# Cross-attention of a decoder rebuilt: one 32-partition strip per head, one-head score products, two-head maxima, two rings of PSUM banks

## The chip, the cores and the metric

The kernel runs on one core of a Trainium2 chip. The metric is device time in microseconds (us), from one launch. Engines: PE is TensorE (products; PEld is its weight loads), DVE is VectorE, ACT is ScalarE, POOL is GpSimd, SP is SyncE, which here only issues DMAs. PSUM has eight banks of 512 fp32 columns on 128 partitions; products are written there, and DVE and ACT read them from there.

## The reference, cut to what matters

A decoder layer over 16 batches of 256 tokens of 128 features, in three stages: a state-space block (`_L0_attn_ref`), the cross-attention below, and a top-1 mixture of eight experts. Only the attention is changed. The context has 1601 keys of 64 features in each batch; there are 16 heads of 8 features.

```python
qh = (q @ Wq + bq).reshape(B, LQ, HEADS, D_K).transpose(0, 2, 1, 3)
kh = (k @ Wk + bk).reshape(B, LKV, HEADS, D_K).transpose(0, 2, 1, 3)
vh = (v @ Wv + bv).reshape(B, LKV, HEADS, D_K).transpose(0, 2, 1, 3)
scores = jnp.einsum('bhqd,bhkd->bhqk', qh, kh) * scale
attn = jax.nn.softmax(scores, axis=-1)
out = jnp.einsum('bhqk,bhkd->bhqd', attn, vh)
return concat @ Wo + bo
```

## The kernel before

Three stages follow one another; the attention (`attention_stage`) takes from 517 to 2212 us of the profile. It loops over 16 batches, and every engine has its own unrolled body for one batch, with hand-placed semaphores.

**Groups and stack.** The 16 heads are four groups of four. Keys and queries are split into two parts of reduced precision (high and low), so that one product over 24 rows per head (8 high by high, 8 high by low, 8 low by high) gives nearly full precision. For a group, `stack` holds 96 rows: three blocks of 32 (four heads of 8 rows each), 1601 key columns and 256 query columns. SP fills it by four DMAs in each group (`fill_stack`, L1060 to L1063). The four heads lie in the same 96 rows, so POOL spreads the queries (`spread_q`, L1149): `qblk` has a copy of the queries for each head, with zeros in the rows of the other heads.

**Maxima.** The softmax needs the maximum over the keys of each query and head. A unit (`unit`, L1263) is one product with queries on the output partitions: 96 rows, 128 queries as weights, 400 key columns; DVE takes its maximum (`reduce_max`, L1419). There are 32 units in a group, 128 in a batch: 4 heads, 2 tiles of queries, 4 quarters of the keys. At the end of a group the eight columns of maxima are negated (L1422), transposed by PE (round "max", L1240), copied to `negT` (L1432) and moved by a DMA (`fill_row`, L1068) into row 96 of `qblk`, beside a row of ones in `stack`. Units run ahead of the scores by 41 (`AHEAD`).

**Scores.** A step is one tile of 128 keys (13 tiles, the last with 65 keys) of one group; 52 steps in a batch. In it PE does two score products (L1297: 97 rows, 128 keys as weights, 512 columns for two heads and 256 queries), ACT takes the exponential of each (L1371, `pT`), and PE multiplies the weights by the values (`attend`, L1275). `attend` has one product for each head into its own 32 output partitions; as these are full fp32 the trace shows two instructions for each, eight in a step.

**Order.** PE's body in a step is score, unit, score, unit, `attend` of the step before, further units (`units_at`, 2 or 3 in a step), and one of 26 rounds (`ROUNDS`): transposes and products that prepare the next batch (ctx, x, q, k, v), the "max" rounds, and the ends of the attention (norm, concat, out, turn, logit). All rounds go through one bank, `ps_x`. The scores have three banks, the units three, `attend` one of two halves (`ps_o`).

**SP's queue** in one batch: row of group 1, keys of the batch after next, row 2, fills 0 and 1 of the next batch, row 3, fill 2, row 4, fill 3. Each fill waits until the scores of that group are done; fill 0 also for the split of the keys by POOL (`split`, L1142 and L1145).

Of the kernel before, what the change touches and what calls it, by code (L numbers as in the profile page):

```python
# [897 lines left out]
def in_turn(eng, pairs, pair):  # L898
# [5 lines left out]
    for j in range(pairs - 3, pairs):  # L904
# [8 lines left out]
HG, G4 = 4, H // 4  # L913
STEPS = G4 * KT
UNITS = 32
BUNITS = G4 * UNITS
AHEAD = UNITS + 9

QUARTER = [(0, 400), (400, 400), (800, 400), (LK - 402, 402)]
KCH = [(c * 512, min(512, LK - c * 512)) for c in range(4)]  # L920
SR = 3 * 32


FIRST_ROUNDS = ([("ctx", c) for c in range(4)] + [("x", 0)] + [("k", c) for c in range(4)] + [("q", 0)]
                + [("v", c) for c in range(4)] + [("max", 0)])
ROUNDS = {1: ("norm", 3), 3: ("concat", 0), 5: ("out", 0), 6: ("x", 0), 7: ("q", 0), 8: ("ctx", 0), 9: ("ctx", 1),
          10: ("max", 1), 11: ("ctx", 2), 12: ("ctx", 3), 14: ("k", 0), 15: ("k", 1), 16: ("norm", 0), 17: ("k", 2),
          18: ("k", 3), 20: ("v", 0), 21: ("v", 1), 23: ("max", 2), 24: ("v", 2), 25: ("v", 3), 28: ("norm", 1), 33: ("turn", 0), 38: ("logit", 0),
          36: ("max", 3), 41: ("norm", 2), 49: ("max", 4)}
ORDER = [ROUNDS[s] for s in sorted(ROUNDS)]  # L930


def first_round(kind, n):

    return FIRST_ROUNDS.index((kind, n)) + 1


def round_of(b, kind, n):

    return b * len(ORDER) + len(FIRST_ROUNDS) + ORDER.index((kind, n)) + 1  # L940

STEP_COST, SUMS_COST = 1024, 1280
ROUND_COST = {"ctx": 512, "x": 256, "k": 512, "q": 112, "v": 1024, "max": 64, "norm": 512, "concat": 256, "out": 768,
              "turn": 256, "logit": 128}
COST = [STEP_COST + (SUMS_COST if s else 0) + (ROUND_COST[ROUNDS[s][0]] if s in ROUNDS else 0) for s in range(STEPS)]


def units_at(s):  # L950

    return [AHEAD + v for v in range(BUNITS * sum(COST[:s]) // sum(COST), BUNITS * sum(COST[:s + 1]) // sum(COST))]


def attention_stage(nc, a, X, ident, pre):
# [3 lines left out]
    with ExitStack() as ctx:  # L959
# [3 lines left out]
        def pb(name, shape):  # L963
# [21 lines left out]
        qblk = sb("qblk", [P, G4, HG, L], F32R)  # L985
        own = sb("own", [SR, HG, 1])
# [3 lines left out]
        pT = sb("pT", [P, 2, HG, L])  # L990
        mx = sb("mx", [P, 2, 2 * HG, 4])
# [16 lines left out]
        ps_s = pb("ps_s", [P, 3, 2, L])  # L1008
        ps_m = pb("ps_m", [P, 3, 512])
        ps_o = pb("ps_o", [P, 2, L])  # L1010
        ps_x = pb("ps_x", [P, 512])

        names = ("w_in w_split keys2_ready first_split zero_done small_done set_done own_done scores exps pv "
                 "units reduced neg_ready bank_full bank_free row_in "
                 "xs_ready parts_ready qblk_ready v_ready keys_in o_copied o_rec ln_steps lnv_done r_ready").split()
# [3 lines left out]
        N_W = 10  # L1019

        CREDIT = 2
        CREDIT3 = 3
        LN_STEPS, END_AT = 10, 6
        HALVES = 2 * STEPS

        def released(b, per_batch, n):


            return b * per_batch + n - 3 + 1 + CREDIT3 + (1 if n < 2 else 0)

        def bank_of(kind, rounds, b):

            return ps_o[:, :, :].rearrange("p t l -> p (t l)") if b is None and kind != "max" and rounds % 2 == 0 else ps_x

        def m_buf(w):

            return (w - AHEAD + BUNITS) % BUNITS % 3

        @block.sync
        def _(sp):  # L1040
# [15 lines left out]
            def fill_stack(n, g):  # L1056

                stack_w = stack[:, :, :].bitcast(F32)
                rows = slice(32 * g, 32 * g + 32)
# [5 lines left out]
            def fill_row(rounds, g):  # L1065

                sp.wait_ge(S["bank_free"], rounds)
                sp.dma_start(qblk[SR:SR + 1, g, :, :].rearrange("o h l -> o (h l)").bitcast(F32), negT[:, :].bitcast(F32)).then_inc(S["row_in"], 16)  # L1068
# [4 lines left out]
            sp.wait_ge(S["parts_ready"], 4)  # L1073
            for g in range(G4):
                fill_stack(0, g)
            fill_row(first_round("max", 0), 0)

            with sp.Fori(0, NB) as b:
                fill_row_at = lambda k: fill_row(round_of(b, "max", k), k % G4)
# [4 lines left out]
                sp.wait_ge(S["parts_ready"], b * 4 + 8)  # L1084
                fill_stack(b + 1, 0)
                sp.wait_ge(S["scores"], b * HALVES + 4 * KT)
                fill_stack(b + 1, 1)
                fill_row_at(3)
                sp.wait_ge(S["scores"], b * HALVES + 6 * KT)
                fill_stack(b + 1, 2)  # L1090
                fill_row_at(4)
                sp.wait_ge(S["scores"], b * HALVES + 8 * KT)
                fill_stack(b + 1, 3)
            for g in range(G4):
                sp.wait_ge(stack_in[g], 64 * (NB + 1))
            sp.wait_ge(S["row_in"], 16 * (G4 * NB + 1))
# [3 lines left out]
        def _(pool):  # L1100
            pool.memset(own[:, :, :], 0.0).then_inc(S["own_done"], 1)
            pool.wait_ge(S["own_done"], 1)
            for part in range(3):
                v = own[32 * part:32 * part + 32, :, 0]
                pool.affine_select(out=v, in_=v, compare_op=ALU.is_gt, fill=1.0, base=0,
                                   pattern=[[DK, HG]], channel_multiplier=-1).then_inc(S["own_done"], 1)
                pool.wait_ge(S["own_done"], 2 + 2 * part)
                pool.affine_select(out=v, in_=v, compare_op=ALU.is_gt, fill=0.0, base=DK,
                                   pattern=[[DK, HG]], channel_multiplier=-1).then_inc(S["own_done"], 1)
                pool.wait_ge(S["own_done"], 3 + 2 * part)  # L1110
# [37 lines left out]
            def spread_q(g, count):  # L1148
                pool.tensor_tensor(out=qblk[0:SR, g, :, :], in0=stack[0:SR, g, LK:].bitcast(F32).unsqueeze(1).to_broadcast([SR, HG, L]),  # L1149
                                   in1=own[:, :, :].to_broadcast([SR, HG, L]), op=ALU.mult).then_inc(S["qblk_ready"], 1)  # L1150
                pool.wait_ge(S["qblk_ready"], count)

# [13 lines left out]
            pool.wait_ge(S["bank_free"], first_round("v", 3))  # L1166
            for g in range(G4):
                pool.wait_ge(stack_in[g], 64)
                spread_q(g, g + 1)
                spread_v(g, KT * (g + 1))  # L1170
            with pool.Fori(0, NB) as b:
                pool.wait_ge(S["bank_full"], b * len(ORDER) + len(FIRST_ROUNDS))
                copy_x((b + 1) % NB, b * 2 + 2)
                split_keys(b + 1)
                for g in range(G4):
                    pool.wait_ge(stack_in[g], b * 64 + 64)
                pool.wait_ge(S["bank_free"], round_of(b, "k", 3))
                split(b * 4 + 4)
                pool.wait_ge(S["bank_free"], round_of(b, "v", 3))
                for g in range(G4):  # L1180
                    if g == 1:

                        pool.wait_ge(S["bank_full"], round_of(b, "x", 0))
                        pool.wait_ge(S["ln_steps"], b * LN_STEPS + LN_STEPS)
                        copy_x(b - 1, b * 2 + 3)
                    pool.wait_ge(stack_in[g], b * 64 + 128)
                    pool.wait_ge(S["scores"], b * HALVES + 2 * KT * (g + 1))
                    spread_q(g, b * 4 + g + 5)
                    pool.wait_ge(S["pv"], b * STEPS + KT * (g + 1) + CREDIT)
# [3 lines left out]
        def _(pe):  # L1193
# [3 lines left out]
            pe.sem_inc(S["pv"], CREDIT)  # L1197

            def bank_round(kind, n, rounds, b):

                bank = bank_of(kind, rounds, b)
                if b is not None or kind == "max":
                    pe.wait_ge(S["bank_free"], rounds - 1)
                elif rounds > 2:
                    pe.wait_ge(S["bank_free"], rounds - 2)
# [14 lines left out]
                elif kind == "logit":  # L1220
                    for t in range(2):
                        last = pe.matmul(bank[:, E * t:E * t + E], xf[:, P * t:P * t + P], pre.wr[:, :], start=True, stop=True)
                elif kind == "k":
                    if b is None and n == 0:
                        pe.wait_ge(S["w_split"], 2)
                    k0, w = KCH[n]
# [3 lines left out]
                elif kind == "q":  # L1230
# [676 lines left out]
```

## Time and profile before

| | |
|---|---|
| median of 3 runs | 2525.22 us (2522.79 to 2525.99) |
| span of the profiled execution | 2521.0 us |
| PE busy | 2120.5 us, 84% of the span |
| DVE, ACT, POOL busy | 1815.1, 1349.8, 861.8 us |
| one batch of the attention (14 loop turns, 669.42 to 2099.81 us) | 102.17 us |
| mean granted PE clock | 0.898 of full |

The profile covers one execution. Its span runs from the first to the last instruction and is 4.2 us under the median of the runs, which also holds what lies around it. In the rows further down, a number after `x` counts instructions; a merged row of the timeline has its start, its length, the engine and the line; "idle before" is the time in which the engine did nothing just ahead of these instructions, with what ended it. The ends of matmuls are modelled, so starts are what the text counts by.

### The profile page before, as it was taken

The numbers are of one execution on the slowest core, as the hardware profiler recorded it, in microseconds if no ns is written. First come the engines' busy times: TensorE is split into PE (matmuls) and PEld (weight loads), VectorE is DVE, ScalarE is ACT, GpSimd is POOL, SyncE is SP. The second block draws the span as 40 slices with busy tenths as digits, with TensorE's granted clock in tenths as the row PEclk, the third lists the DMA queues.
The fourth block names the chain that finished last, engine by engine and source line by source line (L and its number), as shares of the span: only waits on it lengthen the run. The fifth ranks groups of instructions, "written<-read, shape, count | busy, mean of one in ns | idle before, by whom it ended". The sixth has DMA issues, their size and how long they took to land. (4 is left out here: it accounts for less than half of the span.)

```text
span 2521.0 us, 48769 instructions
## 1 busy us (share of the span) xinstructions
PE 2120.5 (84%) x13790; PEld 1307.9 (52%) x13791; DVE 1815.1 (72%) x3584; ACT 1349.8 (54%) x2624; POOL 861.8 (34%) x1296
## 2 busy tenths in 40 slices
PE   3666667569999999999999999999999999908991
PEld 2554545445555555555555655555555555505661
DVE  6999999967777677766777767667676677741225
ACT  3544454416666666666666666666666666602331
POOL 4555555642332332323223323233232322350004
PEclk8878777759999999999999999999999999957995
DMA  7000000031120211111112112021111111220112
GB/s 146 1 1 0 0 0 1 1 65 31 25 42 20 47 31 31 35 27 39 38 24 47 31 24 42 20 47 31 31 35 29 38 38 23 47 63 27 29 29 72
DMA packets 93277, 82.22 MB, mean 33 GB/s; under 512 B 61349, under 2 KB 83502, under 8 KB 93102
## 3 DMA queue, kind: packets, MB, share of 16 engines
q1 hardware_dynamic: 91054, 75.35, 13.8%
q0 software_dynamic: 2048, 4.20, 0.6%
q8 instruction: 152, 2.49, 0.4%
q14 instruction: 23, 0.19, 0.0%
HBM read 21.37 MB, written 9.31 MB: 12 GB/s over the span
## 5 line engine op out<-in xcount | busy, mean ns | idle before, releaser
L1419 DVE TENSOR_REDUCE mx<-ps_m 128x1 f32<-128x400 f32 (+1 forms) x2089 | 1115.1, 570 | 437.0 <-PE ps_m L1263 419.1
L1371 ACT ACTIVATE pT<-ps_s 128x512 f32<-128x512 f32 (+1 forms) x1664 | 904.3, 594 | 407.4 <-PE ps_s L1297 400.7
L1263 PE MATMUL ps_m<-stack,qblk 96*128 96x400 f32 (+1 forms) x2089 | 784.7, 379 | 3.7 <-issue 3.7
L1297 PE MATMUL ps_s<-qblk,stack 97*128 97x512 f32 (+1 forms) x1664 | 735.2, 444 | 48.4 <-issue 48.4
L1275 PE MATMUL ps_o<-pT,V 128*32 128x256 f32 x6656 | 540.9, 397 | 0.0
L1263 PEld LDWEIGHTS ps_m<-stack,qblk 96*128 96x128 f32 x2089 | 410.8, 197 | 185.4 <-DVE mx L1419 173.4
L1297 PEld LDWEIGHTS ps_s<-qblk,stack 97*128 97x128 f32 (+1 forms) x1664 | 321.8, 193 | 203.2 <-ACT pT L1371 105.4
L1149 POOL TENSOR_TENSOR qblk<-stack,own 96x1024 fp32r<-96x1024 f32 x68 | 128.9, 1895 | 661.7 <-DMA stack<-parts 399.4
L1275 PEld LDWEIGHTS ps_o<-pT,V 128*32 128x32 f32 x6656 | 132.1, 109 | 266.9 <-issue 250.4
L1142 POOL TENSOR_TENSOR parts<-kq,unit_col 128x1601 fp32r<-128x1601 f32 (+1 forms) x32 | 55.4, 1732 | 466.4 <-ACT kq L1334 465.2
L294 POOL TENSOR_TENSOR dB<-du,b_sb 128x1024 f32<-128x1024 f32 x56 | 173.1, 3091 | 73.5 <-ACT b_sb L492 64.8
L1159 POOL TENSOR_TENSOR V<-vn,bv 128x32 f32<-128x32 f32 (+1 forms) x884 | 188.7, 253 | 10.6 <-POOL qblk L1149 9.9
L365 PE MATMUL ps_y<-hC,ident 128*128 128x256 f32 x512 | 167.9, 490 | 11.0 <-DVE y L694 5.8
L772 DVE TENSOR_TENSOR_SCAN h<-dA,dB 128x1024 f32<-128x1024 f32 x64 | 172.1, 2689 | 0.8 <-ACT dA L499 0.7
L365 PEld LDWEIGHTS ps_y<-hC,ident 128*128 128x128 f32 x512 | 125.6, 255 | 39.3 <-DVE y L694 7.4
L304 POOL TENSOR_TENSOR hC<-h,c_sb 128x1024 f32<-128x1024 f32 x32 | 85.3, 2665 | 145.6 <-DVE h L772 94.2
L358 PE MATMUL ps_c<-bc,pick 128*128 128x256 f32 x256 | 53.5, 340 | 88.3 <-DVE hC L781 79.3
L499 ACT ACTIVATE dA<-delta,a_neg 128x255 f32<-128x255 f32 x256 | 108.5, 498 | 19.2 <-DVE h L772 13.5
L1843 DVE TENSOR_TENSOR act_<-sg,e_ps_h 128x512 f32<-128x512 f32 x39 | 26.8, 688 | 110.9 <-ACT sg L1741 110.9
L1642 POOL DMA_INDIRECT Y<-y_slots,slot x32 | 31.1, 970 | 205.9 <-DMA y_slots<-yt 196.4
L358 PEld LDWEIGHTS ps_c<-bc,pick 128*128 128x128 f32 x256 | 42.3, 230 | 98.7 <-DVE hC L781 88.4
L492 ACT ACTIVATE b_sb<-ps_b 128x1024 f32<-128x1024 f32 x64 | 64.9, 1014 | 49.6 <-PE ps_b L358 49.6
(283 smaller groups left out, 2082.1 us busy)
## 6 DMA issues: line engine op xcount, KB each, us to landing
stack<-parts SPq DMA_DIRECT2D x136, 232.1 KB, 3.5
stack<-parts SPq DMA_DIRECT2D x68, 200.1 KB, 2.7
keys<-in_ctx_dram SPq DMA_DIRECT2D x18, 384.0 KB
w<-in_L_ffn_w_dram SPq DMA_DIRECT2D x8, 512.0 KB, 6.7
xt<-x_slots SPq DMA_DIRECT2D x42, 64.0 KB, 1.8
x_slots<-zero SPq DMA_DIRECT2D x4, 624.0 KB, 11.1
y_slots<-yt SPq DMA_DIRECT2D x39, 64.0 KB, 1.6
stack<-parts SPq DMA_DIRECT2D x68, 32.0 KB, 2.7
```

The source lines that it names most:

```text
L294: pool.tensor_tensor(out=dB[:, c % 2, :, :], in0=du[:, :].unsqueeze(1).to_broadcast([P, CH, L]), in1=b_sb[:, c % 2, :, :], op=ALU.mult).th ...
L358: last = pe.matmul(ps[:, n, :], pick[:, c * CH + n, :], bc[:, par, s, :], start=True, stop=True)
L365: last = pe.matmul(ps_y[:, 0:L], ident[:, :], hC[:, hc_buf(c), n, :], start=(c == 0 and n == 0), stop=(c == NCH - 1 and n == CH - 1))
L499: last = act.activation(dA[:, c % 2, n, 1:], delta[:, 1:], ACT.Exp, scale=a_neg[:, k:k + 1])
L772: dve.tensor_tensor_scan(flat(h[:, c % 2, :, :]), flat(dA[:, c % 2, :, :]), flat(dB[:, c % 2, :, :]), 0.0, ALU.mult, ALU.add).then_inc(S[" ...
L1149: pool.tensor_tensor(out=qblk[0:SR, g, :, :], in0=stack[0:SR, g, LK:].bitcast(F32).unsqueeze(1).to_broadcast([SR, HG, L]), in1=own[:, :, : ...
L1159: pool.tensor_tensor(out=V[0:p, t, heads, 0:DK], in0=vn[0:p, t, cols].rearrange("p (h d) -> p h d", d=DK), in1=b_v[0:p], op=ALU.add).then_ ...
L1263: pe.matmul(ps_m[:, m_buf(w), 0:cols], qblk[0:SR, g, head, P * tile:P * tile + P], stack[0:SR, g, k0:k0 + cols], start=True, stop=True).th ...
L1275: last = pe.matmul(ps_o[32 * h:32 * h + 32, g % 2, :], V[0:r, kt, HG * g + h, :], pT[0:r, s % 2, h, :], start=(kt == 0), stop=(kt == KT - 1))
L1297: pe.matmul(ps_s[0:r, half % 3, :, :], stack[0:SR + 1, g, P * kt:P * kt + r], qblk[0:SR + 1, g, 2 * i:2 * i + 2, :], start=True, stop=True ...
L1371: act.activation(pT[0:r, s % 2, 2 * i:2 * i + 2, :], ps_s[0:r, half % 3, :, :], ACT.Exp, scale=DK ** -0.5).then_inc(S["exps"], 1)
L1419: dve.reduce_max(mx[:, par, u // 4, quarter:quarter + 1], ps_m[:, m_buf(w), 0:QUARTER[quarter][1]], AX.X).then_inc(S["reduced"], 1)
```

## The change

It replaces the layout of `stack` and what follows from it.

- **Strips.** Head h of a group owns the partitions 32h to 32h+31 of `stack`: 24 rows of its three parts, and row 24 for the ones (keys) and the negated maximum (queries). `qblk`, `own` and `spread_q` are gone. A fill has 16 DMAs of 8 rows where it had 4 of 32; the row of maxima has 2 DMAs into the four strips where it had 1.
- **Scores.** A beat is one head and two tiles of keys: two products of 25 rows and 256 columns with different weights, from and to the same strip, into one bank. A group has 28 beats (7 pairs of tiles, the last with a single tile, by 4 heads), a batch 112. ACT takes the exponential of 512 columns (256 in the last pair).
- **Maxima.** A duo is two products of 24 rows and 400 columns, for two heads in neighbouring strips, into two banks; one `tensor_reduce` takes both maxima. There are 64 duos in a batch, at the odd beats and at two even ones of a group. They run 23 ahead.
- **Values.** `attend` is as before, 52 times in a batch, after the scores of the beats with h = 2 and h = 0. `ps_o` is one bank.
- **Rings.** Scores and ACT's rounds share a ring of three banks, duos and DVE's rounds a ring of two pairs of banks. The 26 rounds are the same, at new places. ACT's exponential at h = 0 waits for the `attend` of two pairs before, which PE issues in the same beat.

```diff
-                sp.dma_start(stack_w[0:32, g, 0:LK], k_hi[rows, :].bitcast(F32)).then_inc(stack_in[g], 16)
-                sp.dma_start(stack_w[0:32, g, LK:], q_hi[rows, :].bitcast(F32)).then_inc(stack_in[g], 16)
-                sp.dma_start(stack_w[32:64, g, :], parts[rows, 0:LK + L].bitcast(F32)).then_inc(stack_in[g], 16)
-                sp.dma_start(stack_w[64:96, g, :], parts[rows, LK + L:].bitcast(F32)).then_inc(stack_in[g], 16)
+                for part, src, c0 in ((0, k_hi, 0), (0, q_hi, LK), (1, parts[:, 0:LK + L], 0), (2, parts[:, LK + L:], 0)):
+                    for h in range(HG):
+                        rows, to = DK * (HG * g + h), 32 * h + DK * part
+                        sp.dma_start(stack[to:to + DK, g, c0:c0 + src.shape[1]].bitcast(F32),
+                                     src[rows:rows + DK, :].bitcast(F32)).then_inc(stack_in[g], 16)
...
-                pe.matmul(ps_m[:, m_buf(w), 0:cols], qblk[0:SR, g, head, P * tile:P * tile + P], stack[0:SR, g, k0:k0 + cols],
-                          start=True, stop=True).then_inc(S["units"], 1)
+                g, d = w // DUOS % G4, w % DUOS
+                half, tile, quarter = 1 - d % 2, d // 2 % 2, d // 4
+                for i in range(2):
+                    rows = slice(32 * (2 * half + i), 32 * (2 * half + i) + KROWS)
+                    last = pe.matmul(ps_m[:, M_RING.bank(b, ("duo", w)), i, 0:cols], stack[rows, g, LK + P * tile:LK + P * tile + P],
+                                     stack[rows, g, k0:k0 + cols], start=True, stop=True)
+                last.then_inc(S["m_full"], 1)
...
-                        pe.matmul(ps_s[0:r, half % 3, :, :], stack[0:SR + 1, g, P * kt:P * kt + r],
-                                  qblk[0:SR + 1, g, 2 * i:2 * i + 2, :], start=True, stop=True).then_inc(S["scores"], 1)
+                rows = slice(32 * h, 32 * h + KROWS + 1)
+                for i, kt in enumerate(range(2 * p, min(2 * p + 2, KT))):
+                    r = P if kt < KT - 1 else KR
+                    last = pe.matmul(ps_s[0:r, S_RING.bank(b, ("exp", beat)), L * i:L * i + L], stack[rows, g, P * kt:P * kt + r],
+                                     stack[rows, g, LK:], start=True, stop=True)
...
+DUO_BEATS = [j for j in range(GBEATS) if j % 2 or j in (10, 24)]
+ROUNDS = {5: ("norm", 3), 8: ("concat", 0), 12: ("out", 0), 13: ("x", 0), 15: ("q", 0), 18: ("ctx", 0), 21: ("ctx", 1),
+          23: ("ctx", 2), 25: ("ctx", 3), 29: ("k", 0), 31: ("k", 1), 33: ("k", 2), 35: ("norm", 0), 36: ("k", 3),
+          38: ("v", 0), 40: ("v", 1), 42: ("v", 2), 43: ("v", 3), 63: ("norm", 1), 70: ("turn", 0), 80: ("logit", 0),
+          91: ("norm", 2)} | {GBEATS * g + MAX_AT: ("max", g + 1) for g in range(G4)}
...
+                for beat in range(BEATS):
+                    g, p, h = beat // GBEATS, beat % GBEATS // HG, beat % HG
+                    score(b, beat)
+                    for w in duos_at(beat):
+                        duo(w, b)
+                    if h == 2 and p:
+                        attend(b, g, 2 * p - 2)
...
+                    if beat in ROUNDS:
+                        kind, n = ROUNDS[beat]
+                        release(kind, n, b)
+                        product(kind, n, b)
```

At the start DVE clears the whole of `stack` (7,428 columns) and `pT` (4,096) to ones in place of four rows of 1,601 columns, ACT's first copy and SP's first fill wait for that, and SP issues all four fills before the first row of maxima.

## Rows read from the trace of the kernel before

**Rows 1.** The page: PE's busy share in 40 slices of the span

```profile
PE   3666667569999999999999999999999999908991
```

**Rows 2.** Busy time in a stretch: 14 turns of the batch loop

```profile
669.42:2099.81 1430.39, 1385.18 (x10129) 798.37 (x10122) 1029.12 (x2269) 911.70 (x1764) 434.63 (x924) 0.97 0.16 34
```

**Rows 3.** Groups of instructions in these 14 turns, shapes kept apart

```profile
L1419 DVE TENSOR_REDUCE mx<-ps_m 128x1 f32<-128x400 f32 x1345 | 735.8, 570 | 297.8 <-PE ps_m L1263 283.2
L1371 ACT ACTIVATE pT<-ps_s 128x512 f32<-128x512 f32 x1344 | 731.2, 595 | 324.6 <-PE ps_s L1297 318.8
...
L1263 PEld LDWEIGHTS ps_m<-stack,qblk 96*128 96x128 f32 x1792 | 349.2, 195 | 151.6 <-DVE mx L1419 144.6 <-issue 0.8
```

**Rows 4.** Timeline of one step without a round (last batch)

```profile
2199.43 0.16 PEld L1275 LDWEIGHTS ps_o<-pT,V 128*32 128x32 f32 x8 [0.32 <-issue]
2199.43 0.64 PE L1275 MATMUL ps_o<-pT,V 128*32 128x256 f32 x8
2200.00 0.13 PEld L1297 LDWEIGHTS ps_s<-qblk,stack 97*65 97x65 f32 x1 [0.41 <-ACT pT L1371]
2200.00 0.45 PE L1297 MATMUL ps_s<-qblk,stack 97*65 97x512 f32 x1
...
2200.29 0.35 PE L1263 MATMUL ps_m<-stack,qblk 96*128 96x400 f32 x1
...
2200.48 0.40 PE L1297 MATMUL ps_s<-qblk,stack 97*65 97x512 f32 x1
...
2200.72 0.35 PE L1263 MATMUL ps_m<-stack,qblk 96*128 96x402 f32 x1
...
2201.00 0.64 PE L1275 MATMUL ps_o<-pT,V 128*32 128x256 f32 x8
2201.57 0.45 PE L1263 MATMUL ps_m<-stack,qblk 96*128 96x400 f32 x1
```

**Rows 5.** Timeline of the expert stage: a 2-row product between 128-row ones

```profile
2401.05 0.39 PE L1685 MATMUL e_ps_h<-w,x_hi 128*128 x1
...
2401.37 0.49 PE L1682 MATMUL e_ps_h<-b,two 2*128 x1
...
2401.79 0.50 PE L1685 MATMUL e_ps_h<-w_hi,x_hi 128*128 x1
2402.12 0.39 PE L1685 MATMUL e_ps_h<-w_hi,x_lo 128*128 x1
...
2402.36 0.39 PE L1685 MATMUL e_ps_h<-w,x_hi 128*128 x1
```

**Rows 6.** Timeline: four 256-column products; four weight loads under 128-column products

```profile
317.18 0.75 PE L358 MATMUL ps_c<-bc,pick 128*128 128x256 f32 x4 [3.64 <-DVE hC L781]
...
2403.37 0.52 PEld L1705 LDWEIGHTS e_ps_y<-w,aT 128*128 128x128 f32 x4
```

**Rows 7.** Timeline at the end of a loop turn: first score of the next

```profile
2001.01 0.79 PE L1297 MATMUL ps_s<-qblk,stack 97*128 97x512 f32 x1 [3.23 <-issue]
```

**Rows 8.** The tile stack, 1000 to 1500 us: the first DMA's issue (ns, min/median/max) and landing

```profile
L1060 SPq DMA_DIRECT2D stack<-parts x20: 507/522/572, 1028.3 to 1484.1; - x20
...
DMA to landing us min/median/max: 2.2/3.2/3.7
```

**Rows 9.** Timeline of the stage's start, up to the first score

```profile
519.14 5.61 DVE L1388 MEMSET V<- 128x6656 f32 x1 [1.36 <-issue]
...
527.63 1.39 DVE L1398 MEMSET stack<- 1x1601 f32 x1 [0.37 <-issue]
...
533.11 0.60 ACT L1329 ACTIVATE ctxT<-ps_x 128x512 fp32r<-128x512 f32 x1 [14.17 <-PE ps_x L1211]
...
542.50 0.60 SPq L1060 DMA_DIRECT2D stack<-parts  x1
...
550.75 15.51 DVE L1419 TENSOR_REDUCE mx<-ps_m 128x1 f32<-128x400 f32 x32 [8.27 <-PE ps_m L1263]
...
570.42 0.63 PE L1297 MATMUL ps_s<-qblk,stack 97*128 97x512 f32 x1
```

More of the change, by code:

```diff
@@ L926 @@
[L926 to L935, printed above, removed]
@@ L938, in round_of @@
[L938 to L952, printed above, removed]
+BY_ACT = ("ctx", "x", "k", "q", "v", "concat", "turn")
@@ new lines, with duos_at @@
+END_AT = 13
+def duos_at(beat):
+    g, j = beat // GBEATS, beat % GBEATS
+    return [AHEAD + DUOS * g + DUO_BEATS.index(j)] if j in DUO_BEATS else []
+S_SLOTS, M_SLOTS = [], []
+for _beat in range(BEATS):
+    S_SLOTS.append(("exp", _beat))
+    M_SLOTS.extend(("duo", w) for w in duos_at(_beat))
+    if _beat in ROUNDS:
+        (S_SLOTS if ROUNDS[_beat][0] in BY_ACT else M_SLOTS).append(ROUNDS[_beat])
+S_BATCH, M_BATCH = len(S_SLOTS), len(M_SLOTS)
+S_FIRST = FIRST_ROUNDS
+M_FIRST = [("duo", w) for w in range(DUOS + 1)] + [("max", 0)] + [("duo", w) for w in range(DUOS + 1, AHEAD)]
@@ L1019, in attention_stage, with pv_done, o_done, exps_done @@
         N_W = 10
[L1021 to L1037, printed above, removed]
+        LN_STEPS = 10
+        FILL = 16 * 16
+        def pv_done(b, g, kt):
+            return b * STEPS + KT * g + kt + 4
+        def o_done(b, g):
+            return b * G4 + g + 2
+        def exps_done(b, g, p):
+            return S_RING.done(b, ("exp", GBEATS * g + HG * p + HG - 1))
         @block.sync
@@ L1196, in _, with product @@
             pe.wait_ge(pre.sems["router_in"], 16)
[L1197 to L1205, printed above, removed]
+            def product(kind, n, b):
+                ring = S_RING if kind in BY_ACT else M_RING
+                tail = isinstance(b, int)
+                if ring is S_RING:
+                    bank = ps_s[:, 0 if tail else ring.bank(b, (kind, n)), :]
+                    full = S["s_full"]
+                else:
+                    bank = ps_m[:, 0 if tail else ring.bank(b, (kind, n)), 0, :]
+                    full = S["m_full"]
                 if kind == "ctx":
@@ L1276, in attend @@
                                      start=(kt == 0), stop=(kt == KT - 1))
                 last.then_inc(S["pv"], 1)
[L1279 to L1280 removed]
+            for kind, n in FIRST_ROUNDS:
+                release(kind, n, None)
+                product(kind, n, None)
             pe.wait_ge(S["set_done"], 1)
[L1282 to L1285 removed]
@@ L1309, in _ @@
-            for kind, n in ORDER[:3]:
-                bank_round(kind, n, round_of(NB, kind, n), NB)
+            for kind, n in M_FIRST:
+                if kind == "duo":
+                    duo(n, None)
+                else:
+                    release(kind, n, None)
+                    product(kind, n, None)
+            pe.wait_ge(S["v_ready"], 4 * KT)
+            for h in range(HG):
+                last = pe.matmul(ps_o[32 * h:32 * h + 32, 0:L], V[:, 0, h, :], pT[:, 0, 0, h, :], start=True, stop=False)
@@ L1312, in _ @@
+            attend(NB - 1, G4 - 1, KT - 2)
+            attend(NB - 1, G4 - 1, KT - 1)
+            pe.wait_ge(S["m_free"], len(M_FIRST) + NB * M_BATCH)
+            product("norm", 3, NB)
+            pe.wait_ge(S["s_free"], len(S_FIRST) + NB * S_BATCH)
+            product("concat", 0, NB)
+            product("out", 0, NB)
         @block.scalar
```

327 lines of the change are left out of this document (170 added, 157 removed).

## The prediction

> **What bounds the kernel now.** The page's slices [rows 1] come first: from slice 10 to 35, which are the attention's batch loop, PE is 90% busy or more. The stretch of 14 loop turns [rows 2] gives 1430.39 / 14 = 102.17 us a batch with PE 97% busy (1385.18), DVE 72%, ACT 64%, and a granted clock of 0.97. A busy PE may still be waiting, so the groups [rows 3] come next: DVE idles 298 us mostly for the units' products and ACT 325 us for the scores, while the weight loads of the units idle 145 us "for DVE". The timeline of a step [rows 4] tells whether that last wait is real. `attend` starts at 2199.43 and the next load at 2200.00, 0.41 of idle time put down to ACT; the same 0.57 stands between 2201.00 and 2201.57, where another kind of product follows. So it is PE's own turn-round and not a wait. PE bounds the loop, by its stream and by what it loses at each `attend`.
>
> The terms, by starts in [rows 4]: a 512-column score with its followers takes 0.29 behind an exposed load and 0.24 otherwise; a 400-column unit 0.19 (2200.29 to 2200.48; 0.18 in the sums); unit to `attend` 0.28; `attend` to the next load 0.57. A step with two units takes 1.57. 52 of them and 24 further units at 0.18 are 86.0 us; the loop's branch costs 3.2 us [rows 7]; the other 13 us of 102.2 are the 26 rounds and waits.
>
> **The change part by part, for one batch.**
> 1. Maxima. Before, 128 units by 0.18 = 23.0 us. After, 64 duos of two products in different strips. Whether two row strips run at the same time no row shows; `attend` does it with column strips: eight products of 256 columns in 0.64 us [rows 4], where one alone takes about 0.12 from start to start ((0.75 - 0.39) / 3, [rows 6]) and these are two-pass ones. Bounds: 0.18 a duo (full overlap) to 0.36 (none). I take 0.19, from the nearest row, `attend`: 12.2 us. Gain 10.8.
> 2. Scores. Columns stay: 104 by 0.24 = 25.0 us; now 208 products by 0.12 = 25.0 [rows 6]. The doubled weight loads stay under products as long as loads start 0.11 apart ((0.52 - 0.19) / 3, [rows 6]). Gain 0.
> 3. Overlap of duo and score. They lie in the same tiling and mostly in other strips. By the diff, `half` is 0 at beats 1, 5, 9 of a group, so the duo there shares strip 1 with its own score but none with the next beat's, and hides under that; from beat 11 to 24 it shares none with its own score and starts with that one's second product. Gain 0.12 by 32 duos and 0.17 by 28, less 8 with a round in between: 3.8 + 3.4 = 7.2 us. Bounds: 0 to 7.2; I take 7.2, as 1 rests on the same row.
> 4. `attend`: 52 before and after; its turn-rounds stay. 0.
> 5. Rounds. They use all 128 rows, so between strip products each is now a change of tiling. The only such change in the trace is the 2-row product [rows 5]: 0.32 into it against 0.24 between equals (+0.08), 0.42 out of it (0.10 for the exposed load, 0.10 for the end of the product before, 0.21 for the columns), and then 0.33 against 0.24 as the next load is exposed too. A change costs 0.09 at the least and 0.20 with the load. 17 rounds stand behind a duo (two changes, of which the old order had paid one load), 9 behind an `attend` (one further change): 17 by 0.29 + 9 by 0.15 = 6.3 us of loss; bounds 4 and 9.
> 6. Waits. DVE: 64 reductions of at most 2 by 0.48 (the spacing in [rows 9], 15.51 / 32) are 62 us, under 71 now [rows 3]; the duo ring of two is freed in time, but "max" is only two beats behind the last duo of its group and its neg reduction, some 0.3 us by 4. ACT: 96 by 0.54 and 16 shorter ones, some 3 us over 56 now; at the change of a group four beats have no `attend` between them and ACT (0.54 a beat) sets the pace for about 0.3 us by 4. With the ACT rounds I take 4 us of loss; bounds 1 and 8.
> 7. POOL's `spread_q` goes; nobody on PE waited for it. 0. SP issues 64 fills of 8 rows for 16 of 32: at 0.51 to 0.57 us each [rows 8] 9 us a group. The tightest is fill 0: row 2 is issued behind beat 45, then 16 issues and 3.2 us of landing, 13.5 us in all; the first duo that reads it is in beat 71, 26 beats or some 17 us later. 0.
> 8. The loop's branch stays: 0.
>
> Sum: -10.8 - 7.2 + 6.3 + 4 = -7.7 us, in 16 batches -123 us. **Start:** clearing takes 11,524 columns at 5.61 / 6,656 = 9.7 us for four times 1.63 now, and ACT's first copy (533.11) waits for it to about 537.6 [rows 9], 4 us later. SP's first fill moves from 542.50 to about 546; it then issues 64, 32 to 38 us, and the first row of maxima lands some 4 us behind them: first score at 582 for 570.4 now. +12 us, bounds 6 and 17. **End:** SP's last fill lands 12 us behind the last score, about where the stage ended before: +1. Total -110 us: the span goes from 2521.0 to 2411. The median of the runs is 4.2 above the span, so 2415 us.
>
> **A rule of the skill.** What carries the change, row strips at the same time, has no row here. The Trainium skill (TensorE: Matmul & The Clock Gate, Part 3) says products in different row strips run together, about 4 ns apart, and gives 3.07 times for four strips of 512 columns, short of four. By the first figure a duo takes the 0.19 of term 1; by the second, as an estimate, 0.36 / (2 by 3.07 / 4) = 0.235, which would add 0.045 by 1024 = 46 us.
>
> **The rivals.**
> - *Weight loads of different strips go one after the other* (the other side). A pair of beats has six loads; at 0.11 apart and 0.19 for the first, the last ends at 0.74 and its product at 0.85, where term 3 needs about 0.60. +0.25 by 52 by 16 = +208: 2623 us, slower. It decides from a spacing of about 0.08. For it: the spacing of 0.11 is one load's full time for 128 columns. Against: the eight loads of `attend`, into four column strips, take 0.16 together [rows 4], though these have 32 columns each.
> - *Duos overlap only in part*: half a load's 0.11 stays exposed in each, +0.055 by 1024 = +56: 2471. The skill's second figure, above, comes near this.
> - *Duo and score do not overlap*, for instance as PE takes up a load only behind the product ahead of it: term 3 is 0, +115: 2530, no change.
> - *Row strips never overlap*: +115 and 0.17 by 1024 = 174: 2704, slower.
> - *Fills or rows of maxima come late*: 16 issues at 0.8 rather than 0.55 make the chain of term 7 as long as its cover; up to 4 us a batch, +64: 2479.
> - *More than forecast*: rounds and waits at their lower bounds (-5.3 a batch) and the start at its own: 2324; half of it, 2370, is as likely.
>
> **How the numbers follow.** About 0.2% (5 us) is what a measurement of this kernel can tell from no change. Chances: forecast 0.42, partly overlapping duos 0.10, no overlap of duo and score 0.12, serial loads 0.12, no strips at all 0.04, late fills 0.10, more than forecast 0.10. Faster by over 0.2%: 0.42 + 0.10 + 0.10 + 0.10, and 0.05 of the 0.12, which lies on the line: 0.77. Slower: 0.16 and 0.04 of that 0.12: 0.20. Same: 0.03. The range holds forecast, the two middle rivals and most of the first edge: 2350 to 2530.
>
> **What would show it.** Right: a batch of some 94.5 us; the two duo products less than 0.02 us apart; 0.12 from a score's second product to a duo in the middle of a group gone; rounds preceded by 0.1 to 0.2 of idle loads; PE still over 90% busy, DVE and ACT idle for its products; the first score near 582. Wrong: duo products 0.11 or 0.18 apart (serial loads, no strips); score waiting for ACT as the longest wait (the ring or `pT` too short); a duo or a score waiting for a DMA (late fills); a clock under 0.97 in the loop. Should the two products of a duo start together and the batch still take 102 us, my account of what PE loses outside the columns is wrong.

## The result, and the profile of the changed kernel

The changed kernel takes 3220.81 us (3219.08 to 3221.32), the kernel before 2525.40 beside it: a ratio of 1.2755, with a 95% interval of 1.2737 to 1.2773. The forecast was 2415, faster; the time lies 691 us above the upper end of its range.

The page shows PE as busy as before [rows 1], and a second line of it the clock. Its digits are the granted clock of TensorE in tenths of full speed, in 40 slices of the span.

```profile
span 3218.9 us, 49740 instructions
PE   3666663799999999999999999999999999991993
PEclk8777776555555555555555555555555555555896
```

Of the columns of busy time, the third number from the right in a row of windows is the granted clock. The stretches here are: two from the start of the attention, the second up to its first score, its first batch, 15 turns of the batch loop, the end of the stage and the first experts, and what follows.

```profile
540.00:551.00 11.00, 7.58 (x39) 6.17 (x39) 4.15 (x10) 6.48 (x14) 2.08 (x10) 0.79 0.10 14
551.00:595.00 44.00, 16.28 (x55) 6.55 (x55) 21.23 (x25) 0.00 (x0) 13.40 (x48) 0.51 0.41 62
595.00:735.50 140.50, 138.24 (x820) 69.94 (x824) 66.34 (x97) 69.14 (x133) 16.08 (x44) 0.50 0.12 19
735.50:2892.80 2157.30, 2098.41 (x12409) 1055.68 (x12409) 1023.76 (x1471) 1048.33 (x2011) 349.90 (x930) 0.50 0.15 24
2892.80:3002.00 109.20, 36.72 (x111) 21.32 (x108) 34.71 (x78) 8.94 (x21) 38.53 (x48) 0.50 0.19 51
3002.00:3040.00 38.00, 38.00 (x185) 25.34 (x183) 10.75 (x26) 11.18 (x25) 0.00 (x0) 1.00 0.10 28
```

A batch takes 2157.30 / 15 = 143.8 us for 102.17 [rows 2], and it takes them at a granted clock of 0.50, which is 1.2 GHz, where it was 0.97 before, so nearly always 2.4 GHz. In the second of these stretches PE waits for the fills and the clock falls from 0.79 to 0.51; in the third it is 98% busy and the clock does not come back, for 16 batches. It is at 1.00 from 3002 us on, when the experts' products have run for a while. The Trainium skill (TensorE: Matmul & The Clock Gate, Part 1) says that the gate is set by how busy the PE has been. Busy time as the profile records it can't be what that means here: the loop is 97% busy at 0.50.

The groups in the loop, shapes kept apart, answer to [rows 3]:

```profile
L1428 ACT ACTIVATE pT<-ps_s 128x512 f32<-128x512 f32 x1440 | 829.3, 598 | 799.5 <-PE ps_s L1307 393.8 <-PE ps_o L1320 390.9
L1475 DVE TENSOR_REDUCE mx<-ps_m 128x2 f32<-128x800 f32 x721 | 707.5, 992 | 875.7 <-PE ps_m L1294 871.1
```

ACT needs 598 ns for 512 columns where it needed 595, and DVE 992 for a duo where two units took 570 each. Both now stand idle half the time, and nearly always for products of PE. Only PE became slow. A pair of beats in the timeline, in answer to [rows 4] (in a merged row the length covers all its instructions):

```profile
1100.81 0.58 PE L1307 MATMUL ps_s<-stack 25*128 25x256 f32 x1
1100.81 0.70 PE L1294 MATMUL ps_m<-stack 24*128 24x400 f32 x2
1101.18 0.75 PE L1307 MATMUL ps_s<-stack 25*128 25x256 f32 x3
1101.87 1.08 PE L1320 MATMUL ps_o<-pT,V 128*32 128x256 f32 x8
1102.88 0.58 PE L1307 MATMUL ps_s<-stack 25*128 25x256 f32 x1
```

The tile `stack` from 1000 to 1500 us gives the length of one such weight load and product (ns, least/median/most), and of one issue of a fill; the last line is that of the duo's loads at 1100.81:

```profile
L1294 PEld LDWEIGHTS ps_m<-stack x444: 280/283/331, 1001.0 to 1498.7; 24*128 24x128 f32 x148
L1294 PE MATMUL ps_m<-stack x444: 529/696/702, 1001.0 to 1498.9; 24*128 24x400 f32 x111, 24*128 24x402 f32 x37
L1091 SPq DMA_DIRECT2D stack<-parts x216: 624/625/1272, 999.8 to 1465.8; - x108
...
1100.81 0.28 PEld L1294 LDWEIGHTS ps_m<-stack 24*128 24x128 f32 x2
```

So the strips do what was asked of them: the score starts together with the duo (both at 1100.81), and the two products of the duo take 0.70 us together, where one by itself is 0.696 long. Their two weight loads take 0.28 together, as one does by itself (0.283). A pair of beats takes 1101.87 - 1100.81 = 1.06 us, at half the clock. `attend` shows the price: 1102.88 - 1101.87 = 1.01 from its start to the next product, for 0.57 in [rows 4], although nothing in it was changed. The Trainium skill (TensorE: Matmul & The Clock Gate, Part 3) says that products in different row strips start about 4 ns apart; this trace agrees, with a difference under 10 ns.

The start, in answer to [rows 9]:

```profile
547.89 8.62 SPq L1091 DMA_DIRECT2D stack<-parts  x12
...
563.40 0.71 PE L1294 MATMUL ps_m<-stack 24*128 24x400 f32 x4 [15.33 <-DMA stack<-parts]
...
591.25 1.08 SPq L1098 DMA_DIRECT2D stack<-negT  x2
595.45 0.78 PE L1307 MATMUL ps_s<-stack 25*128 25x256 f32 x2 [9.46 <-DMA stack<-negT]
```

The first score comes at 595.45 for 570.42. SP issues its 64 fills from 547.89 to 591.25, 0.68 us apart, and the row of maxima stands behind them.

### The profile page after: what moved, and what is told of

The parts are those of the page before. It is cut to its first block and busy times, and to the rows that moved or that the text cites. A ratio compares the mean times of both kernels' runs of the same rounds, so it can differ in the third digit from the quotient of the medians.

```text
span 3218.9 us, 49740 instructions
## 1 busy us (share of the span) xinstructions
PE 2772.6 (86%) x15483; PEld 1516.7 (47%) x15484; DVE 1734.2 (54%) x2540; ACT 1425.9 (44%) x2753; POOL 729.3 (23%) x1221
## 5 line engine op out<-in xcount | busy, mean ns | idle before, releaser
L1475 DVE TENSOR_REDUCE mx<-ps_m 128x2 f32<-128x800 f32 (+1 forms) x1047 | 1020.7, 992 | 1195.2 <-PE ps_m L1294 1188.5
L1428 ACT ACTIVATE pT<-ps_s 128x512 f32<-128x512 f32 (+1 forms) x1792 | 977.0, 567 | 1038.2 <-PE ps_o L1320 521.2
L1307 PE MATMUL ps_s<-stack 25*128 25x256 f32 (+1 forms) x3328 | 985.0, 479 | 51.9 <-issue 31.8
L1307 PEld LDWEIGHTS ps_s<-stack 25*128 25x128 f32 (+1 forms) x3328 | 638.2, 302 | 755.0 <-ACT pT L1428 570.6
L1320 PE MATMUL ps_o<-pT,V 128*32 128x256 f32 (+1 forms) x6672 | 901.7, 635 | 0.0
L1294 PE MATMUL ps_m<-stack 24*128 24x400 f32 (+1 forms) x2094 | 767.6, 647 | 21.2 <-DMA stack<-parts 15.3
L1294 PEld LDWEIGHTS ps_m<-stack 24*128 24x128 f32 x2094 | 377.3, 296 | 29.5 <-issue 16.1
L1320 PEld LDWEIGHTS ps_o<-pT,V 128*32 128x32 f32 (+1 forms) x6672 | 167.9, 140 | 216.3 <-issue 141.7
L365 PE MATMUL ps_y<-hC,ident 128*128 128x256 f32 x512 | 169.4, 494 | 10.4 <-DVE y L694 5.7
L1255 PEld LDWEIGHTS ps_s<-w_kv,ctxT 128*128 128x128 f32 (+1 forms) x442 | 93.1, 311 | 42.8 <-ACT pT L1428 38.9
L1255 PE MATMUL ps_s<-w_kv,ctxT 128*128 128x128 f32 (+1 forms) x442 | 105.3, 408 | 0.0
```

The source lines that it names most:

```text
L365: last = pe.matmul(ps_y[:, 0:L], ident[:, :], hC[:, hc_buf(c), n, :], start=(c == 0 and n == 0), stop=(c == NCH - 1 and n == CH - 1))
L1255: last = pe.matmul(bank[0:r, P * i:P * i + P], ctxT[:, P * t:P * t + r], w_kv[:, 1, part, :], start=(part == 0), stop=(part == 1))
L1294: last = pe.matmul(ps_m[:, M_RING.bank(b, ("duo", w)), i, 0:cols], stack[rows, g, LK + P * tile:LK + P * tile + P], stack[rows, g, k0:k0 + ...
L1307: last = pe.matmul(ps_s[0:r, S_RING.bank(b, ("exp", beat)), L * i:L * i + L], stack[rows, g, P * kt:P * kt + r], stack[rows, g, LK:], star ...
L1320: last = pe.matmul(ps_o[32 * h:32 * h + 32, 0:L], V[0:r, kt, HG * g + h, :], pT[0:r, (KPAIRS * g + kt // 2) % 2, kt % 2, h, :], start=(kt ...
L1428: act.activation(pT[0:r, (KPAIRS * g + p) % 2, 0:nk, h, :], ps_s[0:r, S_RING.bank(b, ("exp", beat)), 0:L * nk].rearrange("p (k l) -> p k l ...
```

## The experiments

The theory after this profile: products over few rows don't hold the clock up, however densely they run. The first rival: it is the order (its pauses for tiling changes, the duos' waits, the long wait at the start) or the overlap of products that the chip answers with a lower clock. Kernels 1 to 4 tell these apart, and the first three of them have the old order. For all ten kernels below, the kernel before took 2523.6 to 2524.5 us beside them.

**1. The old order with few rows.** Nothing of the change is in it. Only the rows of the products are fewer, so a part of each sum is left out.

```diff
-    pe.matmul(ps_m[:, m_buf(w), 0:cols], qblk[0:SR, g, head, ...], stack[0:SR, g, k0:k0 + cols],
+    pe.matmul(ps_m[:, m_buf(w), 0:cols], qblk[0:24, g, head, ...], stack[0:24, g, k0:k0 + cols],
...
-    pe.matmul(ps_s[0:r, half % 3, :, :], stack[0:SR + 1, g, ...], qblk[0:SR + 1, g, ...]
+    pe.matmul(ps_s[0:r, half % 3, :, :], stack[0:25, g, ...], qblk[0:25, g, ...]
```

> The kernel before, its order untouched, but the units read 24 and the scores 25 of their rows (so maxima and scores are incomplete: part of the contraction is left out). Nothing overlaps that did not before. Theory 'rows' (products of few rows do not keep the granted clock up): clock 0.5 in the loop, a step near the 3.15 us that it took in the start at the half clock, so about 189 us a batch and 3900 us in all. Rival 'strips' (the clock fell because products in several strips overlap, or because PE now pauses for ACT between bursts): clock 0.97, 2520 to 2600 us.

Measured: 3824.98 us, ratio 1.5163 (1.5136 to 1.5190), a batch of 183.7 us. The window from 1000 to 2000 us of this kernel, as later of others:

```profile
1000.00:2000.00 1000.00, 990.04 (x3944) 498.97 (x3943) 434.02 (x878) 391.03 (x684) 171.52 (x363) 0.50 0.09 19
```

The old order, with its units one after another in the same rows, runs at 0.50 as soon as its products have 24 and 25 rows. No two strips at once, no new wait and no late fill is needed for it.

**2. The same with 56 and 57 rows**, two strips' worth, in place of 24 and 25.

> The same with 56 and 57 rows. Theory 'rows': something between; either the full clock of 97 rows (2525 us) or the half clock of 24 (3900 us), which tells on which side half the array lies. Rival 'strips': 0.97, 2520 to 2600 us.

Measured: 3823.43 us, ratio 1.5153 (1.5127 to 1.5178).

```profile
1000.00:2000.00 1000.00, 990.33 (x3945) 499.86 (x3944) 434.23 (x878) 391.05 (x684) 171.54 (x363) 0.50 0.09 19
```

Twice the rows give nothing back.

**3. The old order with 72 and 73 rows.**

> The kernel before with units of 72 and scores of 73 rows (the third part of the operands' split loses its last rows and the row of maxima is left out). The runs at 24 and 56 rows both stood at the half clock, 3825 and 3823 us; 97 rows are at full. Theory 'the array's strips in use count': 73 rows occupy three of the four 32-row strips as 57 occupy two, and the clock is full or nearly so, 2525 us. Theory 'only what fills nearly all rows counts': half, 3820 us. The same 3820 is expected by a third, that products smaller than half the array are a class of their own, only if 73 falls in it, which it does not.

Measured: 3344.93 us, from 3285.12 to 3437.01. Here, and in two kernels below, the clock wanders within a run, so that the runs of one kernel differ by up to 5% and no ratio is given. The clock in 40 slices:

```profile
PEclk8877876558885555558655555555955555895896
```

Some batches run mostly at the high level, in 109 to 114 us, others at the low one, in 173.3. The kernel before has 96 and 97 rows in these products and 0.97 [rows 2]. Neither of the two times that were expected came out. What wanders shows in windows of the kernel before (the first two lines) and of this one (the next three), and in the first product of a loop turn of this one:

```profile
2000.80:2007.60 6.80, 6.59 (x26) 4.06 (x29) 3.06 (x7) 3.47 (x6) 5.15 (x15) 0.50 0.01 2
2007.60:2103.20 95.60, 92.59 (x702) 53.06 (x694) 70.47 (x156) 61.66 (x120) 25.89 (x52) 1.00 0.17 36
...
966.50:1512.60 546.10, 540.38 (x2281) 294.37 (x2279) 251.51 (x512) 224.09 (x399) 101.88 (x217) 0.50 0.09 19
1512.60:1594.50 81.90, 80.88 (x613) 46.41 (x609) 61.33 (x136) 54.21 (x105) 21.80 (x47) 1.00 0.18 37
1594.50:2318.20 723.70, 713.14 (x3007) 388.96 (x3007) 331.02 (x674) 295.25 (x525) 132.84 (x283) 0.50 0.09 19
...
1596.78 0.79 PE L1297 MATMUL ps_s<-qblk,stack 73*128 73x512 f32 x1 [3.30 <-issue]
```

The kernel before loses the clock as well, in the pause of a loop turn [rows 7], and has it back 6.8 us later, for the 95.6 us up to the next pause. With 72 and 73 rows the high level, once reached, also lasts to the pause of the turn, 81.9 us here; then the clock stays low for 723.7 us, over several turns. All six stretches at the high level in this trace's loop end at such a pause, the last one at the loop's end. So here few rows don't take the clock away in mid-batch: they seldom bring it back after a pause.

This run also settles what runs 1 and 2 leave open. They are not free of changes of tiling: from a unit to a round takes 0.63 us there and 0.50 in the low batches here, and from a round to a score some 0.35 for 0.07 to 0.09, so that a low batch is 183.7 us there and 173.3 here. With 72 and 73 rows none of this is paid, and the clock is at 0.50 for 546 and 724 us all the same.

In the kernel before, most of the weights or columns are zeros, since `qblk` has zeros in the rows of the other three heads; so the zeros in the data did not cost it the clock, while leaving rows out did.

**4. The new order with wide products.** Every duo and score product of the changed kernel takes all four strips, so no two run at the same time and rounds change no tiling.

```diff
-                    rows = slice(32 * (2 * half + i), 32 * (2 * half + i) + KROWS)
+                    rows = slice(0, 3 * 32 + KROWS)
...
-                rows = slice(32 * h, 32 * h + KROWS + 1)
+                rows = slice(0, 3 * 32 + KROWS + 1)
```

> The changed kernel, order and rings untouched, but every duo and score product reads 120 or 121 rows, over all strips (scores of four heads are summed, the row of maxima is written as zeros, the exponential's scale is a quarter: the output is not the reference's). Products no longer overlap. Theory 'rows': clock 0.97, and then about 18 us a batch more than my 94.5, so 108 to 115 us a batch, 2600 to 2750 us, far under 3221 although nothing overlaps. Rival 'strips/pauses of the new order': if the pauses are the cause the clock stays 0.5 and the time rises by some 500 us to about 3800.

Measured: 2609.63 us, ratio 1.0336 (1.0316 to 1.0356), a batch of 105.8 us.

```profile
1000.00:2000.00 1000.00, 959.22 (x7783) 640.44 (x7782) 641.30 (x931) 627.92 (x1263) 217.95 (x576) 0.95 0.20 32
...
551.30:599.10 47.80, 27.32 (x79) 14.63 (x79) 23.09 (x26) 1.67 (x3) 12.74 (x44) 0.50 0.36 56
599.10:698.10 99.00, 95.82 (x811) 63.98 (x803) 67.02 (x98) 64.97 (x132) 16.12 (x44) 1.00 0.18 29
```

Same instructions, same queues, same waits, with less of the overlap that the change was made for, and 611 us less. Its start has long waits too (15.19 and 5.82 us for DMAs), and its clock is low there as well; but it is at 1.00 from 599.10 us on, 4 us after the first score. The rival falls from both sides: the new order holds 0.95 with wide products, the old one 0.50 with narrow ones.

**5. More work of full rows in the changed kernel.** If the rows decide, then work that is added can make it faster. Each `attend` is issued two or three times over (the sum comes out in the same proportion, norm divides it out).

```diff
+                for again in range(2):
-                for h in range(HG):
-                    last = pe.matmul(ps_o[32 * h:32 * h + 32, 0:L], V[0:r, kt, HG * g + h, :], ...
+                    for h in range(HG):
+                        last = pe.matmul(ps_o[32 * h:32 * h + 32, 0:L], V[0:r, kt, HG * g + h, :], ...
```

> The changed kernel with each attend done twice into the same sums (numerator and denominator both double, nothing is left out). It adds 8 column-strip products of 128 rows per attend. Theory 'rows': work of 128 rows can bring the clock back; if this dose does, a batch is 94.5 + 52 by 0.43 = 117 us and the whole about 2800 us, faster than 3221 with more work. If the dose is too small: clock 0.5, 144 + 52 by 0.86 = 189 us a batch, 3940 us. Rival 'strips': 3940 us, whatever the dose.

Measured, with each issued two times: 3337.45 us (3268.41 to 3363.24). The clock wanders between its levels, so neither of the expected times came out. A batch of 117.9 us and one of 182.0 us in the same run:

```profile
912.30:1094.30 182.00, 177.53 (x1251) 88.57 (x1246) 68.59 (x99) 69.47 (x135) 23.34 (x62) 0.53 0.12 19
...
2873.10:2991.00 117.90, 112.96 (x1251) 61.48 (x1247) 67.85 (x99) 66.04 (x135) 23.35 (x62) 0.91 0.18 30
```

> The changed kernel with each attend done three times into the same sums (nothing is left out; the ratio cancels the factor). In the run with two, whole batches at the full clock took 117.9 us where others at the half clock took up to 182. Theory 'rows': three hold the clock at full throughout, a batch is 117.9 + 52 by 0.43 = 140 us, the whole about 3150 us: half as much again of value products, and less time than with two (3337 us) and than the changed kernel (3221). Rival 'the dose makes no difference, the clock in that run wandered by itself': 0.7 again and about 3800 us.

Measured, with each issued three times: 3122.25 us, ratio 1.2379 (1.2355 to 1.2402). With 104 `attend` more in each batch it is 99 us faster than the changed kernel. Its windows and its timeline:

```profile
1000.00:2000.00 1000.00, 963.68 (x12055) 531.09 (x12050) 497.57 (x718) 477.23 (x971) 170.81 (x452) 0.94 0.16 26
```

```profile
1801.42 1.50 PE L1321 MATMUL ps_o<-pT,V 128*32 128x256 f32 x24
1802.85 0.61 PE L1239 MATMUL ps_m<-wr,xf 128*128 128x8 f32 x4
```

This gives what the strips are worth at the high level, worked out rather than run. 24 instructions of `attend` take 1.50 us where 8 take 0.64 [rows 4], so a further `attend` costs 0.43. A usual batch of the tripled kernel takes 136.5 us at 0.95; less 104 by 0.43 it is 91.8. The fastest of the doubled one, 117.9 at 0.91, less 52 by 0.43, is 95.5. The shortest of the tripled one, 135.3 at 0.96 (its line stands with run 8), gives 90.6. So the figure falls as the clock rises, and at the 0.97 of before it is some 90 us. This is an estimate, without the waits that the added work may cover. The forecast had 94.5.

**6. Only the scores wide.** The duos stay in their strips, so every step between duo and score changes the tiling.

```diff
-                rows = slice(32 * h, 32 * h + KROWS + 1)
+                rows = slice(0, 3 * 32 + KROWS + 1)
```

> The changed kernel with the scores alone widened to 121 rows and the duos left in their strips (scores of four heads are summed, the row of maxima is zero, the exponential's scale a quarter: not the reference's output). Theory 'rows': this keeps 53,248 of the batch's narrow columns wide; whether that suffices is open. If the clock is full, a batch is 94.5 + 7.2 (no overlap with scores) + 64 by 0.3 for the two changes of tiling around each duo = 121 us, 2850 us in all; at the half clock about twice the stream, 3900 us. Rival 'strips that overlap bring the clock down': 0.5, 3900 us.

Measured: 3591.12 us (3500.06 to 3604.68), wandering. Two batches near the high level, and a batch of 185 us at the low one:

```profile
1411.36:1656.36 245.00, 240.20 (x1661) 129.14 (x1662) 137.30 (x197) 137.64 (x269) 46.88 (x124) 0.87 0.17 28
2000.00:2185.00 185.00, 183.87 (x834) 94.30 (x827) 69.33 (x98) 71.33 (x134) 23.43 (x62) 0.50 0.11 19
```

The first of the two takes 122.0 us, where the prices of the prediction's term 5 had given 121. But 121 was for 0.97, and these two ran at 0.87; going by 185 us at 0.50, they would take some 111 to 114 at 0.97. And half the columns in wide products did not keep the clock at the high level.

**7. A duo in one strip.** Both products of a duo come from the first of its two strips, one after the other, in the changed kernel (two of four heads get the maximum of their neighbour, which the softmax divides out).

```diff
-                    rows = slice(32 * (2 * half + i), 32 * (2 * half + i) + KROWS)
+                    rows = slice(64 * half, 64 * half + KROWS)
```

> The changed kernel with both products of a duo in the same strip (the maxima of two of the four heads are those of their neighbours). Clock 0.5 as before. Theory 'strips do overlap': the second product no longer runs beside the first, 400 columns at the half clock are 0.34, by 1024 duos = 350 us, less what then hides under a score: 3400 to 3570 us. Rival 'the strips' starts lie together in the trace, but the work does not': 3221 us.

Measured: 3383.49 us, ratio 1.3408 (1.3384 to 1.3431); a batch of 154.1 us at 0.50, 10.3 more than the changed kernel's, and the whole is 17 us under the least that was expected.

```profile
1803.50 0.58 PE L1307 MATMUL ps_s<-stack 25*128 25x256 f32 x1
1803.51 0.70 PE L1294 MATMUL ps_m<-stack 24*128 24x400 f32 x1
1803.51 0.79 PE L1307 MATMUL ps_s<-stack 25*128 25x256 f32 x3
1804.01 0.97 PE L1294 MATMUL ps_m<-stack 24*128 24x400 f32 x3
```

The second product of the duo no longer runs with the first (1804.01 for 1803.51), but scores of other strips still run beside it.

**8. The same with each `attend` tripled**, to have it at the high level, against the tripled kernel of 5.

> The changed kernel with three attends in a row (which held the clock up at 0.95, 3122 us) and both products of a duo in one strip (two of four heads get their neighbours' maxima). It prices the overlap at the full clock, which the half-clock pair could not: there one strip cost 10.4 us a batch. At the full clock the second product's 0.17 to 0.18 by 64, less what hides under scores: 5 to 11 us a batch, 3200 to 3300 us. If the overlap is worth nothing at the full clock: 3122.

Measured: 3163.91 us, ratio 1.2526 (1.2505 to 1.2547); a batch of 140.0 us.

```profile
1000.00:2000.00 1000.00, 970.16 (x11851) 535.96 (x11847) 488.12 (x697) 472.85 (x955) 163.49 (x434) 0.98 0.15 25
```

Undoing the strips within the duos costs 42 us, 2.6 a batch by the medians and 3.5 by the batches, under the range that was expected. But the clock is 0.98 here and 0.94 in its partner, which hides about half of it. Batches with the same clock show the price, two of the tripled kernel of 5 (the first two lines) against two of this one:

```profile
1529.74:1666.31 136.57, 131.78 (x1664) 72.92 (x1660) 68.35 (x99) 65.81 (x134) 23.37 (x62) 0.95 0.16 26
2353.58:2488.89 135.31, 130.78 (x1664) 72.44 (x1660) 68.34 (x99) 65.83 (x134) 23.37 (x62) 0.96 0.16 26
...
1258.83:1401.03 142.20, 138.50 (x1663) 76.14 (x1659) 68.44 (x99) 66.53 (x134) 23.35 (x62) 0.95 0.15 25
2241.21:2382.61 141.40, 137.52 (x1663) 75.78 (x1659) 68.44 (x99) 66.64 (x134) 23.35 (x62) 0.96 0.15 25
```

At 0.95 the strips within the duos are worth 5.6 us a batch, at 0.96 6.1: inside the 5 to 11 that were expected for a batch. Why the clock is higher here was not tested.

**9. The kernel before with `attend` in pairs.** If what surrounds an `attend` costs PE as much as read, the old kernel can have it more cheaply: 28 places in a batch in place of 52, with `pT` four steps deep.

```diff
-        pT = sb("pT", [P, 2, HG, L])
+        pT = sb("pT", [P, 4, HG, L])
...
-                    if s:
+                    if s and kt % 2 == 0:
+                        if kt:
+                            attend(b, g, kt - 2)
                         attend(b, (s - 1) // KT, (s - 1) % KT)
```

> The kernel before with the attends of two steps done together where both are of one group (28 places in a batch in place of 52; pT has four buffers in place of two; nothing is left out). My account of the old step: what PE loses around each attend beside its columns is 0.10 ahead, 0.10 behind and 0.10 for the next exposed load. If it holds, 24 by 0.30 by 16 = 115 us less: 2410 us. If the two rings of three banks are too short for PE's burst in the steps without an attend: between 2450 and 2525 us. If the turn-round is no real loss: 2525 us.

Measured: 2413.15 us (2412.0 to 2416.2), ratio 0.9565 (0.9548 to 0.9581), a batch of some 95.5 us. It is the fastest kernel of the study.

```profile
700.00:2000.00 1300.00, 1258.97 (x9871) 831.52 (x9869) 968.81 (x2200) 861.01 (x1716) 425.44 (x905) 0.97 0.17 36
```

```profile
1803.49 1.07 PE L1275 MATMUL ps_o<-pT,V 128*32 128x256 f32 x16
1804.49 0.27 PE L1240 MATMUL ps_x<-ident,neg 128*8 128x128 f32 x1
```

Sixteen instructions stand in one place, and the next product starts 1.00 after them rather than twice 0.57. 111.4 us less over 24 by 16 places is 0.29 for each; the clock stays 0.97.

## Why the prediction was wrong

**The step that failed** is the one under the whole sum: every term was priced by durations at 0.97 of the clock, for products of 24 and 25 rows, of which the trace of before has none. "A clock under 0.97 in the loop" stood among the signs of being wrong, but it was no rival, and had neither a price nor a chance. Runs 1 and 4 show the cause: with narrow products the old order runs at 0.50 too (3825 us), and the new order is back at the high level with wide ones (2610 us). It is worth 143.8 less some 90 us in each batch, or less 94 with the waits of term 6 added: some 800 to 860 us in 16, an estimate. No rival of the prediction came near: its slowest was 2704.

**The terms**, apart from the clock:
- *Terms 1 and 3, maxima and overlap.* Duos have strips that run together, as taken. Serial loads are refuted: two loads of a duo take 0.28 as one does, and a pair of beats, which would need 0.85 with them, 1.70 at half the clock, takes 1.06. The sum for both is about sound: at 0.95, run 4 has no overlap (105.8), the changed kernel would have 91.8, and with the forecast's 6.3 of term 5 between them the overlap gives 20 us, for 18.0 forecast. Its division is less so: undoing the strips within duos takes back 5.6 to 6.1 us at an equal clock (run 8), of the 10.8 of term 1. As scores of other strips still run beside the duo there, a part of what it loses may be covered; this was not separated.
- *Term 5, tiling changes.* A low batch of run 1 has 10.4 us more than one of run 3, 0.40 for each of its 26 rounds; that is 5 to 6 us at the high level, an estimate, for 6.3. Run 6 measured 122.0 for 121, but at 0.87 of the clock. At 0.97 some 111 to 114 would be left, so the prices look somewhat too high, and that those two numbers agree is luck.
- *Term 6, waits.* Run 4 has the order and its waits, but no changes of tiling: 105.8 - 102.2 = 3.6 us, for 4. A part of it is the clock, 0.95 for 0.97, which leaves 1 to 2 us by the batches of the tripled kernel (1.3 us less from 0.95 to 0.96).
- *Terms 2, 4, 7 and 8.* Their price of 0 is not measured singly. Fills are not late: in the whole span the duos waited 15.3 us for a fill, all of it at the start (the row at 563.40).
- *Batch.* -7.7 was forecast; about -12 comes from the runs of 5, or -8 with the waits of term 6 added. The whole kernel at the high level would take about 2525 less 192 to 128, and 25 for the start: 2358 to 2422, around the forecast of 2415 or under it. This is an estimate; the kernel never runs like that.
- *Start.* +25 for +12. The first fill was 2 us later than taken, and 64 issues took 43.4 us, not 32 to 38, of which the sum used the 32 (546 + 32 + 4 = 582). The price was that of L1060 alone, 0.52 [rows 8], the cheapest of the four fills of a group. The other three, of 32 rows each, took 0.79, 0.58 and 0.59, so 0.62 on average, and an issue of 8 rows takes 0.62 too; they stand 0.68 apart. The landing of the row, 4.2 us, was right. The lines that [rows 8] leave out, of the kernel before from 1000 to 1500 us:

```profile
L1061 SPq DMA_DIRECT2D stack<-parts x20: 584/790/1258, 1028.9 to 1484.7; - x20
L1062 SPq DMA_DIRECT2D stack<-parts x20: 582/584/977, 1030.2 to 1485.3; - x20
L1063 SPq DMA_DIRECT2D stack<-parts x20: 590/592/598, 1030.8 to 1486.0; - x20
```

**Could it have been saved?** Doubled work of full rows (22 us a batch) does not hold the clock, and 90 + 22 is already above 102. Run 4 has the high level and has lost the gain. Whether four strips at work at once would hold it was not tried.

**What stays open.** The runs tell that the rows of the products decide and that work of full rows between them counts. They don't tell by what measure. Nor do they tell whether products of 24 rows would keep the high level if nothing interrupted them. The changed kernel comes to its first batch at the low level and never leaves it, and so do runs 1 and 2; the kernel before (0.50 from 551 to 571 us, with its first maxima of 96 rows) and run 4 come to it at the low level as well, and leave it. No kernel without the pause at the loop turn was run.

## What to carry to other kernels

A kernel whose products use a quarter of the rows can take nearly twice as long as with all of them (a batch of 183.7 us for 102.2), as TensorE falls to 1.2 GHz and stays there; so a packing of strips has to win about that factor, or be mixed with enough work of full rows, before it wins at all. When an edit makes products narrower, the clock is a rival of its own: price the whole stage at the lower level and give it a chance. And a cheaper gain often lies where the engine turns round: putting two `attend` in one place brought the 4.4% that the strips were expected to bring.

## What the runs showed of the hardware

- PE 99% busy with products of 24 or of 56 rows runs at a granted clock of 0.50 for the whole stage; with 72 and 73 rows it goes to and fro between the levels; with 96 and 97, three quarters of them zeros in one operand, it has 0.97.
- The pause of some 3.2 us at a loop turn takes the clock to 0.50 even with 97 rows, for 6.8 us. With 72 and 73 rows it stayed there for 546 and 724 us after two such pauses, though the high level had lasted up to the second for 82 us.
- Work that is added can pay by the clock: 104 further `attend` in a batch, and the kernel is 99 us faster (3122.25 for 3220.81).
- The low level hits PE alone: an exponential took 598 ns, for 595 before.
- A DMA of 8 rows from SP takes 0.62 us to issue, those of 32 rows 0.52 to 0.79, 0.62 on average: four times as many of a quarter of the rows hold SP four times as long.
- An `attend` put behind another costs 0.43 us where one in a place of its own costs 0.29 more.
